# The queries' copy on another engine, the constants' load in two parts, and new turn tables

### Which function is being tuned?

```python
h = emb[x] + POS_ENC
for l in range(4):                       # 8 heads of 8; the change acts here
    q, k, v = h @ wq[l], h @ wk[l], h @ wv[l]
    att = softmax(q @ k.T / sqrt(8)) @ v
    h = layernorm(h + att @ wo[l] + bo[l], gamma[l], beta[l])
    h = layernorm(h + relu(h @ w1[l] + b1[l]) @ w2[l] + b2[l], gamma[l], beta[l])
...
# then: a causal attention with 8 heads of 64, a grouped-query attention with
# rotary tables and 2-of-8 experts (silu), a single-head attention of 64, and
# 2-of-8 experts (gelu), each between normalisations
```

### Which lines change?

ScalarE, not VectorE, now copies the turned queries, in a piece of its own behind the copy of the keys. The constants with 128 rows behind the identity, one load before, become two; these, and the rest of the constants with 65 rows, are issued only when the first chain's token rows have landed. What reads the second part waits for a count of 32 on the identity's semaphore. The digits of all five tables are others too: the same pieces in another order. ScalarE's table has one more digit for each copy, VectorE's one fewer.

```diff
--- before.py
+++ after.py
@@ -232,59 +232,60 @@
 TURNS = {
     "PE": (
-        "0033112002031130120101102302302301203210132013201230132103120132310232123010323200121303032110102331"
+        "0031312002011031023101213201302201302130130201320103123021302301323021021321003320210213030312103123"
...
     "ACT": (
-        "0123001120231320300010010012120001123113201132120032223313332100321322210313333312233020300001001212"
+        "0123001120021132323010301010010021010021132302301132102332223301023103120322131233331312302030202330"
...
     "DVE": (
-        "0000330103023331301102101010200103021231132131232322222300333330000011111110020200223232111210013033"
+        "0000313002303331110232010113200001013113122232322232003333300001100010101101220302320211122113303303"
...
@@ -301,7 +302,7 @@
 MADE_FOLD = MADE_CLEAR + 9
 MADE_DVE = MADE_FOLD
 MADE_ACT = 4 * 5
-LOADED = (16, 16, 16, 32)
+LOADED = (32, 16, 16, 32)
 
 
 def tower(nc, x, table, packed, shapes, out, turns=TURNS):
@@ -418,7 +419,8 @@
         eye_loaded, qkv_loaded, rows_loaded, fold_loaded = sig["moved"]
         ids_loaded, rest_loaded = sem("ids_loaded"), sem("rest_loaded")
         folded_pe, made_dve, made_act = sem("folded_pe"), sem("made_dve"), sem("made_act")
-        n_eye, n_qkv = W["eye"][2] + W["enc"][2], W["tok_qkv"][2]
+        last_loaded = eye_loaded
+        n_eye, n_qkv, n_tok = W["eye"][2] + W["enc"][2], W["tok_qkv"][2], W["gqa_ln1"][1]
 
         out_v = out.rearrange("b (t p) d -> p (b t) d", p=P)
 
@@ -560,6 +562,7 @@
             if g == 0:
                 pe.wait_ge(made_dve, MADE_DVE)
                 pe.wait_ge(made_act, MADE_ACT)
+                pe.wait_ge(last_loaded, 32)
             wait("xn", TILES + 1)
             turn(xn[c], bs)
             yield
@@ -876,7 +879,10 @@
                 wait("k_turned")
                 eng.copy(kT[c][:].rearrange("p q s -> p (q s)"), bs.bitcast(BF16)).then_inc(sig["kT"][c], 1)
                 yield
-                wait("q_turned", 2)
+                wait("q_turned")
+                eng.copy(qTa[c][:].rearrange("p q s -> p (q s)"), bt.bitcast(BF16)).then_inc(sig["qTa"][c], 1)
+                yield
+                wait("q_turned")
                 for half in range(2):
                     eng.copy(qTb[c][:, 2 * half:2 * half + 2, :].rearrange("p q s -> p (q s)"),
                              bs.bitcast(BF16)[:, half * 2 * S:(half + 1) * 2 * S]).then_inc(sig["qTb"][c], 1)
@@ -950,7 +956,7 @@
             yield
 
             if g == 0:
-                eng.wait_ge(rest_loaded, 16)
+                eng.wait_ge(last_loaded, 32)
                 eng.wait_ge(made_dve, MADE_DVE)
 
             def features(gate_copies):
@@ -1203,9 +1209,7 @@
                 yield from step(dve.tensor_copy(q_slots[:, :, 3:5], heads(rest[c][:, 0]).to_broadcast([P, n_heads, 2, TOK_HD])))
                 yield from step(dve.tensor_tensor(q_slots[:, :, 5], rest[c][:, 0].rearrange("p (h k) -> p h k", k=TOK_HD), q_slots[:, :, 3],
                                        ALU.subtract), "q_parts")
-                wait("q_turned")
-                dve.tensor_copy(qTa[c][:].rearrange("p q s -> p (q s)"), bt.bitcast(BF16)).then_inc(sig["qTa"][c], 1)
-                yield
+                cnt("q_turned")
                 for q in range(PAIRS):
                     wait("scores")
                     dve.tensor_reduce(nm[c][:].rearrange("p (t q a) -> p a t q", t=TILES, a=2)[:, :, :, q],
@@ -1244,6 +1248,8 @@
                 yield from normalise_scaled(xn[c], h[c], "tok_beta", *lay, "h")
 
 
+            if g == 0:
+                dve.wait_ge(last_loaded, 32)
             yield from moments(h[c])
             yield from normalise_centred(h[c], xn[c], "xn")
             for t in range(TILES):
@@ -1566,8 +1572,11 @@
                     sp.dma_start(W[parts], packed[parts]).then_inc(fold_loaded, 16)
                 yield
                 sp.wait_ge(made_dve, 2)
+                sp.wait_ge(sig["rows"][0], 16 * TILES)
                 sp.dma_start(W[VS][0:VS, n_qkv:], packed[VS][:, n_qkv:]).then_inc(rows_loaded, 16)
-                sp.dma_start(W[P][:, n_eye:], packed[P][:, n_eye:]).then_inc(rest_loaded, 16)
+                sp.dma_start(W[P][:, n_eye:n_tok], packed[P][:, n_eye:n_tok]).then_inc(rest_loaded, 16)
+                sp.wait_ge(eye_loaded, 16)
+                sp.dma_start(W[P][:, n_tok:], packed[P][:, n_tok:]).then_inc(last_loaded, 16)
                 yield
             sp.wait_ge(sig["nmT"][c], cnt.at("nmT", 1))
             for a in range(2):
```

More of the change, by code:

```diff
@@ L245 @@
-        "1303101001023223221332301012302310231012103123102232033132123232013103223013202101301012301201001123"
-        "2323223222233333"
+        "0031312002011031023101213201302201302130130201320103123021302301323021021321003320210213030312103123"
+        "1010210230312320213012310120312102313023023120320123210013202303121001103123021031001220323012010323"
+        "2131310320321230213123012023123102033021202013103121023103102321021020230320101332103132013201231213"
+        "1232013203123103023203231010101320210210210230321021231321321231230102030302301013013013201320132012"
@@ new lines @@
+        "3021012121213023200131203023032321311311321203122320120133201201001301323331320320132101032120310212"
+        "3233021301232303103123201320210100113013201012001120020212301313012320313322301302032102313021030132"
+        "1320320123013230203212310012303102103230211031031023012010132201302102132132130210123012323202301232"
+        "1302013032032301231032120131223102103021020123013020123312013123103210321320302312310031203023012130"
+        "3211023113020123102020130213201012331203203123023121321320303120313221302330101033102321021021021023"
@@ L247 @@
+        "1031231203213213210320312030321301303102321010210210210231321031023213020032030213012323313101113301"
+        "2222323012033312312301002312011301230221021301233213022013212303031132320101202130321021001130000111"
+        "1232232222333333"
     ),
     "ACT": (
-        "0123001120231320300010010012120001123113201132120032223313332100321322210313333312233020300001001212"
-        "0012011231112230222311002231330110233302213311333202003020301000131001111112020011232322301222301122"
-        "3303331133222133320200302030100130100111111202011232322322230013322001333223311110332202200001133331"
@@ L252 @@
[L252 to L256, removed]
@@ L257 @@
-        "0013131330002021101201011132230230121220333213033023101013010123002312011002323001231100112311230223"
-        "33120212332320013220111030330100111200112100130100000111112222322223322233322333222223333333"
+        "0123001120021132323010301010010021010021132302301132102332223301023103120322131233331312302030202330"
+        "0100011100112112023330211201232220330123310231023223111130230230002023003100013311110200211232311212"
+        "3022032122331010333222131121033203302200000033011331200120112111221213222300322103103333322331111022"
@@ new lines @@
+        "3022000031123313321211202200300101301300323320112101112202123022313213323123330210310121302012013031"
+        "2103203200131100322110011232233201320221333001303011123230100011122002210211001100113202210122200122"
+        "3122333333330233323301320203310031030103010111122020011233223022032122331100333121321103230330200200"
+        "0132210030111313111020121022220223103221300321332333221133212103220330000000131032123130110211120022"
+        "1122230302313100321323332213312113200320203000001313011233200112011122222133021032200313313332233113"
@@ L259 @@
+        "1132022200000331331122121120223003313133001022000211101223132013102220332313213033102332103012012312"
+        "3010023121130200322111003232210130221132233030311332021010001112200212300112002221110022211301320000"
+        "111133332222223333333333"
     ),
     "DVE": (
-        "0000330103023331301102101010200103021231132131232322222300333330000011111110020200223232111210013033"
-        "3032222012101333130130200202013213212131121323222230033303030300112211100101202022201010111033022023"
@@ new lines @@
+        "2220101023233100033112123213113112322032202223003303330011000011011122000222221131301103332320101010"
+        "2020321132132231313111200332300200232023223333330001100111112200022222011110313022201230230103130312"
+        "1223331321231121010232303202020033300000313133300110101122222211210011011331023232202323201113221122"
+        "1212000333323033230003000000333111311010012101213021301122222121212122100122233230020033332303030101"
+        "0030300311132321003311003212013211112122222211122211330212022132301323013233301201333330003033331201"
@@ new lines @@
+        "3120113123001132222220000111310000121120311333030100131301000011111222223322220001112222222223300301"
+        "3110031130033103112220010313133222000121221022033330120201020333013333133311113232233322333200222302"
+        "0200310313333300011010112200011212122102303013103103030022322121313313111123220020323302002022223113"
```

(16 more changed lines are left out.)

### What did one profiled run look like?

The page is one execution under the profiler, slowest core; times in us unless marked ns, Lnnn a source line. Parts: engine busy times, 40 slices in busy tenths (PEclk is TensorE's granted clock), DMA queues, the critical chain, the costliest instruction groups (busy, mean ns, idle before and its releaser), DMA issues.

```text
span 901.9 us, 19187 instructions
## 1 busy us (share of the span) xinstructions
PE 769.9 (85%) x7272; PEld 521.3 (58%) x7272; DVE 643.8 (71%) x2290; ACT 509.7 (57%) x1040; POOL 205.1 (23%) x532
## 2 busy tenths in 40 slices
PE   3787897998899998998787987889899999889876
PEld 2455465555567875656444554656556887656543
DVE  6868847778677687757677488687978586876553
ACT  1586664667633344546657757677683424547564
POOL 5113032131442112004211132222233022111210
PEclk9898896899999999999879889999999999999987
DMA  6000000000000000000000000000000000000000
GB/s 191 2 3 1 1 2 1 1 1 1 5 8 5 1 2 1 2 1 1 7 1 8 1 2 1 2 1 2 2 1 2 2 2 1 2 1 2 1 7 6
DMA packets 3771, 6.40 MB, mean 7 GB/s; under 512 B 2806, under 2 KB 3078, under 8 KB 3488
## 3 DMA queue, kind: packets, MB, share of 16 engines
q1 hardware_dynamic: 3168, 4.67, 1.8%
q0 software_dynamic: 512, 0.53, 0.3%
HBM read 4.59 MB, written 0.52 MB: 6 GB/s over the span
## 4 chain that ended last, share of the span: by engine, by line
PE 51%; DVE 26%; ACT 13%; issue 5%; POOL 2%; DMA 2%; SPq 0%; DVEq 0%; ACTq 0%
DVE nm L1211 7%; PE both L520 5%; PE both L445 5%; ACT pr L887 4%; PE both L711 4%; PE both L454 4%; PE both L438 3%; PE both L545 3%; PE both L742 3%; PE both L554 2%; PE both L497 2%; PE both L599 2%; PE both L613 2%; PE both L772 2%; DVE s L1283 1%
## 5 line engine op out<-in xcount | busy, mean ns | idle before, releaser
L1211 DVE TENSOR_REDUCE nm<-both 128x4 f32<-128x1024 f32 x128 | 154.6, 1219 | 20.2 <-PE both L497 19.7
L887 ACT ACTIVATE pr<-both 128x1024 f32<-128x1024 f32 x128 | 129.9, 1035 | 19.5 <-PE both L511 18.8
L1455 POOL TENSOR_SCALAR var<-mv 128x2 f32<-128x2 f32 x104 | 22.6, 217 | 286.0 <-DVE mv L1067 160.3
L1456 POOL TENSOR_TENSOR rstd<-var,minus_half 128x2 f32<-128x2 f32 x120 | 85.2, 711 | 9.6
L445 PE MATMUL both<-resident,hT 128*128 128x64 f32 (+3 forms) x416 | 82.0, 324 | 5.8 <-ACT hT L843 5.1
L445 PEld LDWEIGHTS both<-resident,hT 128*128 128x128 f32 x416 | 65.8, 210 | 21.5 <-ACT hT L843 9.6
L843 ACT COPY hT<-both 64x256 f32<-64x256 f32 x120 | 43.3, 367 | 55.1 <-PE both L438 54.6
L497 PE MATMUL both<-rT 64*128 64x256 bf16 x512 | 54.1, 294 | 22.0 <-DVE nm L1211 16.5
L520 PE MATMUL both<-pr,v 128*32 128x256 f32 x1024 | 65.1, 397 | 6.9 <-ACT pr L887 6.8
L454 PE MATMUL both<-eye_b,vb 128*128 128x128 bf16 x768 | 62.3, 236 | 9.4 <-POOL vb L1492 3.7
L511 PE MATMUL both<-rT 64*128 64x256 bf16 x512 | 52.2, 285 | 17.3 <-ACT pr L887 13.3
(11 more groups left out here) (234 smaller groups left out, 2005.1 us busy)
## 6 DMA issues: line engine op xcount, KB each, us to landing
resident<-packed SPq DMA_DIRECT2D x1, 2600.0 KB, 13.9
pr<-packed SPq DMA_DIRECT2D x1, 512.0 KB
out<-s SPq DMA_DIRECT2D x8, 64.0 KB, 2.0
resident<-packed SPq DMA_DIRECT2D x1, 426.6 KB
tokens<-table,ids POOLq DMA_INDIRECT x16, 2.7
rT<-nmT SPq DMA_DIRECT2D x16, 4.0 KB
resident<-packed SPq DMA_DIRECT2D x1, 195.0 KB
resident<-packed SPq DMA_DIRECT2D x1, 128.0 KB, 2.9
```

The source lines that it names most:

```text
L887: eng.activation(pr[c][:, 2 * q:2 * q + 2, :], both[c][:], ACT.Exp, scale=TOK_HD ** -0.5).then_inc(sig["exp"][c], 1)
L1211: dve.tensor_reduce(nm[c][:].rearrange("p (t q a) -> p a t q", t=TILES, a=2)[:, :, :, q], both[c][:].rearrange("p a (t s) -> p a t s", t=T ...
L1456: pool.tensor_tensor(rstd[c][:], var[c][:], minus_half[:], ALU.pow).then_inc(sig["rstd"][c], 1)
```

### What were the times without the change?

| what | value |
|---|---|
| median of 3 runs | 895.54 us (891.4 to 898.61) |
| the profiled execution, its own time | 903.66 us, span 901.9 us |
| granted TensorE clock, mean | 0.937 of full speed |
| TensorE busy | 769.9 us, 85% |
| VectorE busy | 643.8 us, 71% |
| ScalarE busy | 509.7 us, 57% |
| GpSimd busy | 205.1 us, 23% |
| TensorE waits for the maxima of L1211 (scores of L497) | 30.2 us weight loads, 16.5 us matmuls |
| TensorE waits for the exponentials of L887 (scores of L511) | 27.7 us weight loads, 13.3 us matmuls |
| TensorE waits for the queries' copy, L1207 | 9.4 us weight loads, 2.1 us matmuls |
| TensorE waits for the keys' copy, L877 | 2.2 us matmuls |
| the 2600 KB load of constants, issue to landing | 13.9 us |

### Faster or slower?

Slower: a run takes 2.2% more time than it did.

| what | before | after |
|---|---|---|
| median, 4 runs each | 897.08 us (891.4 to 903.32) | 918.31 us (917.71 to 921.83) |
| ratio, 95% interval | | 1.0222 (1.0169 to 1.0275) |
| profiled execution | 903.66 us | 918.21 us, span 916.4 us |
| TensorE busy | 769.9 us | 775.3 us |
| VectorE busy | 643.8 us | 630.7 us |

The changed kernel is slower by about 21 us; by the interval the slowdown is real, between 1.7% and 2.8%. The two profiled executions differ by 14.5 us of span; since the profiled one of before, at 903.66 us, took longer than any of its four timed runs, the traces serve for where the time lies, and the ratios for how much it is.

The account below looks back on a forecast made before the run. No engine was taken as the limit alone: TensorE was busy 85% of the span, with VectorE and ScalarE working alongside. From 895.5 us it subtracted 4 (start), 1 (copy) and 2.5 (tables), giving 888 us, range 874 to 902.

Parts of the forecast that it names:

- The start gains 4 us: Kernel start: bulk constants held until the first chain's rows land, TensorE starting about 4.5 us earlier; 4 us gained.
- The queries' copy on ScalarE gains 1 us net: First model's layers: 32 copies move; VectorE loses 21.9 us of work, ScalarE gains 32.4 us; balance 1 us gained.
- The queries come about 0.4 us later: Within a chain: queries arrive about 0.4 us later, since ScalarE copies the keys first; counted within the copy's balance.
- The new tables gain 2.5 us: All engines: a new order can close some of TensorE's 132 us idle time; 2.5 us gained, the widest term.
- The way to the other side: ScalarE, second stretch: a third of 32 copies delay awaited exponentials 1.01 us each; about 905 us; over 1% slower: 0.14.

### Why was the prediction wrong?

The forecast was 888 us, a gain of 1%, in a range of 874 to 902; the kernel took 918.31 us against 897.08, a ratio of 1.0222 (1.0169 to 1.0275). In each layer TensorE computes the scores twice: VectorE takes the maxima from the first, ScalarE the exponentials from the second.

**The main cause, as far as the old order of work shows it, is the load that the change puts on ScalarE; the new tables of turns add a smaller cost.** With the copy's move alone, everything else as before, the kernel took 914.65 us against 899.74 (ratio 1.0160, interval 1.0116 to 1.0203). With the copy kept on VectorE and a copy of the same shape merely added to ScalarE it took 917.11 us against 899.06 (1.0180, 1.0132 to 1.0227). ScalarE's 32 copies of 1.02 us are 32.6 us of work, and 14.9 us of them, nearly half, came out at the end (18 of 33.5 us for the added copies). It is so though ScalarE was busy only 57% of the span.

The two costs do not simply add up. With the whole change, but the copy back on VectorE, the kernel took 926.45 us against 899.74 (1.0283, 1.0233 to 1.0334), no faster than with the copy on ScalarE. So the load explains the slowdown of the old order, and taking the load out of the new order does not bring it back. Both added kinds of copy stood at the same places of an order made without them; whether an order made for them would bear the load is not shown. The new tables of this change do not.

Step by step:

1. *The start gains 4 us.* Right in mechanism; the size is not shown. With the constants' loads of the change alone TensorE started at 9.70 us in place of 13.89, and the time was 900.58 us against 899.74 (ratio 0.9985, 0.9952 to 1.0019, which holds a gain of 4 us as well as none). The forecast took the first chain's lead for that of all four. The bulk, released at 9 us, ran beside the lookups of later chains, and VectorE had to wait for the second chain's rows: that chain began 2.4 us earlier, not 4.2.

2. *The queries' copy on ScalarE gains 1 us net.* This is the step that failed most, in sign and size: it cost 12 to 15 us (ratio 1.0134 with the constants' new loads, 1.0160 without). The forecast set VectorE's relief against ScalarE's load and let the relief win. It read the worth of the relief from 46.7 us of waits for the maxima, a sum of weight loads' and matmuls' waits, which overlap. Of the relief little is to be seen: with the copy gone VectorE waited 45.8 us for TensorE's scores, 19.7 before, and so spent in waiting what it saved in copying; those scores themselves waited for the copy. With the move (relief, load and later queries) the ratio was 1.0160, with the load alone 1.0180, and their intervals overlap: relief and later queries together are within some 6 us of nothing, and neither was measured by itself. The load was paid: where the moved copy stood on ScalarE, the scores waited for it 21.1 us in weight loads and 13.7 us in matmuls (7.3 and 2.1 us for VectorE's copy before); where the copy was only added, the waits for exponentials rose from 27.7 and 13.3 us to 34.9 and 20.3 us. The Trainium skill says in "Trainium Architecture — The Big Picture", "The five engines, in one table", that ScalarE is not for simple arithmetic and that VectorE is faster per element. The trace agrees for this shape: 1.02 us against 0.68 us.

3. *The queries come about 0.4 us later, without a price of its own.* The waits for them did grow, from 2.1 to 13.7 us in matmuls, but late queries are not needed for the cost: with the copy kept on VectorE and ScalarE loaded, the waits for the queries were as before and the kernel was as slow. ScalarE runs its pieces in a fixed order, so a microsecond put in at one place delays whatever stands behind it, the next chain's exponentials or the queries.

4. *The new tables gain 2.5 us.* This step failed too, in sign. Without them, with the rest of the change, the kernel took 912.33 us (1.0134, up to 1.0173); with them 1.0222 (from 1.0169), so they added some 0.9%, 6 to 8 us, at the edge of the noise. With the copy back on VectorE in the new order it was 926.45 us (1.0283), so the new order doesn't suit the old placing either. The forecast hoped that a new order closes idle time of TensorE; with the whole change this went from 132 to 141 us of the span. In the changed kernel TensorE's waits for the moved copy are down to 11.0 us in weight loads and 4.6 us in matmuls, so the new order does find room for it; the maxima are waited for longer instead, 32.8 and 20.0 us against 25.5 and 13.6 us with the old order and the same copy. The new order even spares ScalarE eight loads of its function tables, 10.3 us of work, without a gain. Which part of the run holds the cost was not settled: kernels that changed order half way lost more at the seam than the effect is large, and single traces put some 6 of 11 us behind the last layer.

5. *The way to the other side.* The forecast named ScalarE's exponentials being held up by a third of the 32 copies, an order that fits worse by a few us, and 905 us. The direction was the right one, and both of its costs were found; the share of the copies' time that came out was nearer a half. The named wait grew where the copy was only added. Where it was moved, the waits for the exponentials grew little (28.9 and 15.1 us from 27.7 and 13.3), and those for the queries' copy grew instead.

Part of the cost may have gone through TensorE's clock. Over all runs, twice the shortfall of the mean granted clock times the span gives the time at half clock (1.2 GHz, the rest at 2.4): 109 us for the kernel before (mean clock 0.9396, 13 runs) and 123 us with the copy alone moved (0.9328, 4 runs). Among the 13 runs, each microsecond at half clock went with 0.42 us of time. An estimate from these: 6 of the 14 us that this move cost (by the means of its runs, 914.5 and 901.0 us) go with the clock, and the rest with waiting. The runs do not show which of the two brings the other: a kernel with the new order in its first part and the old one in its last had a mean clock of 0.942, no lower than before, and was 2.3% slower. The forecast had no term for the clock.

### What carries over to other kernels?

When several engines hand work round in a fixed order, price a moved instruction on the engine that receives it at a good part of its full length (here about half), even where that engine is 57% busy; and be slow to credit the engine that gives it up, which here only waited longer for its neighbour. Two experiments tell most about such a question: the move alone in the old order, and the load alone without the move. A third, taking the move back out of the finished change, can answer otherwise, as it did here: then the order and the move depend on each other, and no single part is the whole cause. Of three kernels spliced from two orders, two were slower than either whole one (1.0274 and 1.0358 against 1.0134 and 1.0222), so compare whole ones.

### What was unexpected in the hardware?

The earlier start of 4.2 us on TensorE is not to be told from nothing at the end (ratio 0.9985, 0.9952 to 1.0019).

Small lookups are slow beside a bulk load: of the eight at the start, the median took 8.4 us from issue to landing before, beside the load of 2600 KB, and 4.2 us in the changed kernel, where that load begins later; over the whole run before, the median was 2.7 us.

Clock drops are in part each kernel's own scatter: the same kernel before took 897.34 us at a mean granted clock of 0.944 and 906.1 us at 0.933. One drop of about 20 us near 800 us showed in the trace of the changed kernel (window 800 to 820 us: clock 0.55, 96 matmuls in place of 157), and taking it away by the old order in that part left the median where it was, 919.73 us against 918.31. It was not chance alone: from 800 to 860 us the two traces with the new tables have a clock of 0.85 and 0.83, and those of four kernels in the old order 1.00, 1.00, 1.00 and 0.93. But a visible drop, even one that comes back, is no proof of a cause.
